# Cutting the rows of a deformable convolution kernel into five blocks instead of six

## The chip, the cores and the metric

The kernel runs on the 8 cores of one Trainium2 chip. There are four images of 64 rows by 64 columns. Each core takes half an image, with the rows of the odd halves turned upside down, so that all cores run the same program on different data, and nothing passes between them. The metric is device microseconds of the slowest core.

## The reference

Two layers follow each other. The first is a bottleneck with a deformable 3x3 convolution, the second a grouped bottleneck whose input and middle are masked in cells of 8 by 8 pixels.

```python
# layer 0
out = relu(bn1(conv2d(x, w1)))                    # 1x1, 1024 -> 256 channels
offset = conv2d(out, w_off, pad=1, bias=b_off)    # 3x3, 256 -> 18: a (dy, dx) for each of 9 taps
out = deform_conv3x3(out, offset, w2)             # below
out = relu(bn2(out))
out = relu(bn3(conv2d(out, w3)) + x)              # 1x1, 256 -> 1024
# deform_conv3x3: for each tap and pixel four corners of the moved position, weighted and summed
val = gather(y0, x0)*(wy0*wx0) + gather(y0, x1)*(wy0*wx1) + gather(y1, x0)*(wy1*wx0) + gather(y1, x1)*(wy1*wx1)
return einsum('nckhw,ock->nohw', val, w2)
# layer 1: all three convolutions in groups (4), 1x1, 3x3, 1x1
out = relu(gconv(relu(gconv(x * m1, w1)) * m2, w2)) * m2
return relu(gconv(out, w3) + x)
```

## The kernel before

**First part (to about 126 us).** The whole image goes through the first 1x1 convolution in eight tiles of 512 pixels. Each float32 matmul by layer 0's large weights is made of three matmuls on a high and a low half (`hi*hi + lo*hi + hi*lo`). The result is transposed and stored to a table in HBM, `corner_table`, in which one entry of 4 KB holds the four corners of a position (4 x 256 channels). In the same part the offsets of the first row blocks are computed (`offconv`, L474; `turn_offs`, L497; `offs_copy`, L745; on VectorE `positions`, L928, `batch_floors` and `batch_samples`), from which the entry and four weights of each pixel and tap follow.

**Second part.** A core owns 33 rows (32 and one that its neighbour half needs). `BLOCK_ROWS` (L35) cuts them into blocks; a block of r rows has 64 r pixels, `BLOCK_TILES` tiles of 128 pixels, the last of which may be a half. A *group* is one tap of one block (`GROUPS`, L78): six blocks and nine taps give 54 groups. For each tile of a group:

- GpSimd issues one indirect DMA (L451) that fetches an entry of 4 KB for each of the 128 pixels into one of `GS = 7` slots of the ring `corners`. It may do so once the tile that used the slot seven tiles earlier has been read to its end (`TILE_USED`, L447).
- ScalarE weighs a first corner into a sum (`weigh`, L783), VectorE adds the others (`interpolate`, L1037, one multiply-add of 256 channels each). A tile with an even number in its group has two sums (two corners by ScalarE, two by VectorE); one with an odd number has one sum (one by ScalarE, three by VectorE). `PARTS` (L81) splits a group into tiles 0, 1 and tiles 2, 3; ScalarE and VectorE take the parts one after another.

Then, for the group as a whole, and for each half m of the channels:

- TensorE transposes the sums into `psV` (`turn_val`, L550, two sums accumulating in place), ScalarE copies that into `valT_hi` (L796), VectorE makes the low half `valT_lo` (L1044), and TensorE runs the tap's six matmuls (`tap`, L569 to L571) over all pixels of the block into `psD`. A block has at most 512 pixels there, one bank of PSUM.

**Order.** All engines follow a list written out by hand: step s runs the nine groups of block s, and between them, at nine *positions*, what remains of earlier blocks. For block s - 1: batch norm (L807, the first read of `psD` when the block's last tap is done), the 1x1 convolution to 1024 channels (`conv3`, L592 to L597), the residual sum (`y_add`, L1066; `y_relu`), and layer 1's first convolution (`gconv1`, L616; `ga_mask`). For block s - 2 and the rows of block s - 1 that are complete: layer 1's 3x3 convolution (`gconv2`, L633; `gb_mask`), its last (`gconv3`, L669), the sum (`out_add`, L1112), the last relu (`out_relu`) and the store. I call all this the side work of a step. A 3x3 convolution needs the row below, so the rows that leave (`OUT_ROWS`, L44) lag by one: 5, 6, 6, 6, 5, 4. After the last block's taps (step `N_B`) what is left of the last two blocks runs alone: the tail.

TensorE's and VectorE's instructions are issued in this order and none passes another on the same engine.

Of the kernel before, what the change touches and what calls it, by code (L numbers as in the profile page):

```python
# [31 lines left out]
OWN = HALF + 1  # L32
N_A = IMG // ROWS

BLOCK_ROWS = [6, 6, 6, 6, 5, 4]  # L35
N_B = len(BLOCK_ROWS)
START = [sum(BLOCK_ROWS[:b]) for b in range(N_B)]
BLOCK_PX = [r * IMG for r in BLOCK_ROWS]
# [33 lines left out]
RAW = 4  # L72
XR = 5
GS = 7
SUMS = 5


GROUPS = [(h, k, BLOCK_TILES[h]) for h in range(N_B) for k in range(TAPS)]  # L78
# [58 lines left out]
def build_program(nc, x, maskr, w1, w2, w3, woff, boff, bn, gw1, gw2, gw3, consts, out):  # L137
    with ExitStack() as ctx:
# [198 lines left out]
        def position(calls, p, f, *args):  # L337
            calls.setdefault(p, []).extend(lambda a=a: f(*a) for a in args)
# [119 lines left out]
        def _(pe):  # L458
# [15 lines left out]
            def offconv(b):  # L474

                rows, px = BLOCK_ROWS[b], BLOCK_PX[b]
                if b == 0:
                    pe.wait_ge(woff_turned, 1)
                elif b != 2:
                    pe.wait_ge(offs_ready, max(1, b - 1))  # L480

                end = START[b] + rows
                tiles = range(START[b] // ROWS, min(end, HALF - 1) // ROWS + 1)
                pe.wait_ge(mid_ready, 2 * (max(STEP_OF[t] for t in tiles) + 1))
                pe.wait_ge(window_edge, 2 if end >= HALF else 1)
                bank = off_bank(b)
                last = {group: n for n, (_, _, group) in enumerate(OFF_MM)}
                for n, (m, j, group) in enumerate(OFF_MM):
                    ky, kx = j // 3, j % 3
                    lo, hi = max(0, 1 - kx), min(IMG, IMG + 1 - kx)  # L490
                    i = START[b] + ky
                    mm = pe.matmul(rows_of(bank[32 * group:32 * group + 32, 0:px])[:, :, lo:hi], woff_sb[:, m, j, :],  # L492
                                   window[:, m, i:i + rows, lo + kx - 1:hi + kx - 1],
                                   start=(m, j) in OFF_FIRST, stop=last[group] == n)
                mm.then_inc(offconv_done, 1)

            def turn_offs(b):  # L497

                pe.wait_ge(offs_ready, b + 1)
                if b:  # L500
                    pe.wait_ge(coord, CRD_READ[b - 1])
                for tile in range(BLOCK_TILES[b]):
                    mm = pe.transpose(psR[1][:, tile * P:(tile + 1) * P], offs[:, tile * P:(tile + 1) * P], ident)
                mm.then_inc(offs_turned, 1)
# [23 lines left out]
                    offconv(0)  # L528
            turn_mid(N_A - 1)
            offconv(1)  # L530
            offconv(2)
            turn_offs(1)
            offconv(3)
            turn_offs(2)
            offconv(4)
            turn_offs(3)

            def turn_val(g, m):

# [141 lines left out]
            for s in range(STEPS):  # L681
                calls = {}
                c = s - 1
                if s == 0:
                    position(calls, 0, offconv, (5,))
                    position(calls, 0, turn_offs, (4,))
                    position(calls, 1, turn_offs, (5,))
                if 2 <= s < N_B:
                    position(calls, 0, gconv2, (c - 1, range(3, 7)))
                    position(calls, 1, gconv2, (c - 1, range(7, TAPS)))  # L690
                elif s == N_B:
                    position(calls, 0, gconv2, (c - 1, range(3, TAPS)))
                if 1 <= s < N_B:
                    for m in range(KC):
                        position(calls, 1 + (m + 1) // 2, conv3, (c, m))
                    position(calls, 5, gconv1, (c, 0))
                    position(calls, 7, gconv1, (c, 1))
                    position(calls, 8, gconv2, (c, range(0, 3)))
                if 2 <= s < N_B:
                    for pair, p in enumerate((3, 6, 7, 8)):  # L700
                        position(calls, p, gconv3, (c - 1, pair))
                if s == N_B:
                    position(calls, 1, conv3, (LAST, 0), (LAST, 1), (LAST, 2), (LAST, 3))
                    position(calls, 1, gconv3, (LAST - 1, 0))
                    position(calls, 1, conv3, (LAST, 4), (LAST, 5))
                    position(calls, 1, gconv3, (LAST - 1, 1))
                    position(calls, 1, conv3, (LAST, 6), (LAST, 7))
                    position(calls, 2, gconv1, (LAST, 0), (LAST, 1))
                    position(calls, 3, gconv3, (LAST - 1, 2))
                    position(calls, 4, gconv2, (LAST, range(0, 5)))  # L710
                    position(calls, 4, gconv3, (LAST - 1, 3))
                    position(calls, 4, gconv2, (LAST, range(5, TAPS)))
                    position(calls, 5, gconv3, *((LAST, pair) for pair in range(KC // 2)))
                run_step(s, group, calls)

        @block.scalar
        def _(act):
# [51 lines left out]
                mid_relu(N_A - 1, half)  # L769
            for half in range(2):  # L770
                pixels_copy(N_A - 1, half)
            for b in range(1, 4):
                offs_copy(b)

            def weigh(g, part):
# [64 lines left out]

            for part in range(len(PARTS[0])):
                weigh(0, part)
            offs_copy(4)
            weigh(1, 0)
            for s in range(STEPS):
                calls = {}
                c = s - 1
                if s == 0:
                    position(calls, 0, offs_copy, (5,))
                if s >= 1:  # L850
                    position(calls, 0, deformed_relu, (c, 0), (c, 1))
                    position(calls, 0, deformed_high, (c, 0), (c, 1))
                if s >= 3:
                    position(calls, 0, out_relu, (c - 2, 6), (c - 2, 7))
                if s >= 1:
                    for m in range(KC):
                        position(calls, 2 + (m + 1) // 2, y_relu, (c, m))
                if 2 <= s < N_B:
                    for pair, p in enumerate((4, 7, 8)):
                        position(calls, p, out_relu, (c - 1, 2 * pair), (c - 1, 2 * pair + 1))  # L860
                if s == N_B:
                    position(calls, 6, out_relu, *((LAST - 1, m) for m in range(KC)))
                    position(calls, 8, out_relu, *((LAST, m) for m in range(KC)))
                run_step(s, group, calls)

        @block.vector
        def _(dve):
# [255 lines left out]

            for part in range(len(PARTS[0])):
                interpolate(0, part)
            positions(3)
            for s in range(STEPS):
                calls = {}
                c = s - 1
                if s == 0:  # L1130
                    position(calls, 1, positions, (4,))
                    position(calls, 2, positions, (5,))
                    position(calls, 3, batch_floors, (len(BATCHES) - 1,))
                    position(calls, 4, batch_samples, (len(BATCHES) - 1,))
                    position(calls, 8, clear_ga, ())
                if s >= 3:
                    position(calls, 0, out_add, (c - 2, 6), (c - 2, 7))
                if s >= 1:
                    position(calls, 1, deformed_low, (c, 0), (c, 1))
                if s == N_B:  # L1140
                    position(calls, 1, gb_mask, (c - 1, 0), (c - 1, 1))
                    position(calls, 1, y_add, (c, 0), (c, 1))
                elif s >= 2:
                    position(calls, 2, gb_mask, (c - 1, 0), (c - 1, 1))
                if s >= 1:
                    for m in range(2 if s == N_B else 0, KC):
                        position(calls, 2 + (m + 1) // 2, y_add, (c, m))
                if 1 <= s < N_B:
                    position(calls, 8, ga_mask, (c, 1))
                if 2 <= s < N_B:  # L1150
                    for pair, p in enumerate((4, 7, 8)):
                        position(calls, p, out_add, (c - 1, 2 * pair), (c - 1, 2 * pair + 1))
                if s >= 2:
                    position(calls, 5, ga_halo, (c,))
                if s >= 1:
                    position(calls, 6, ga_mask, (c, 0))
                if s == N_B:
                    position(calls, 7, ga_mask, (c, 1))
                if s == N_B:
                    position(calls, 7, out_add, *((LAST - 1, m) for m in range(KC)))  # L1160
                    position(calls, 8, gb_mask, (LAST, 0), (LAST, 1))
                    position(calls, 8, out_add, *((LAST, m) for m in range(KC)))
                run_step(s, group, calls)
# [81 lines left out]
```

## Time and profile before

| | us |
|---|---|
| median of 3 runs (457.12 to 467.74) | 462.5 |
| the profiled execution | 460.18 |
| its span on the slowest core, core 2 | 458.4 |
| spans of the eight cores | 446.4 to 458.4 |
| TensorE matmul busy | 414.3 (90%) |
| VectorE busy | 335.0 (73%) |
| ScalarE busy | 264.6 (58%) |
| GpSimd busy | 162.2 (35%) |

The shares are over the whole span, and its parts have different limits: before 126 us the image's first convolution and its loads, from 126 us to 430 us groups with side work, then the tail. A busy TensorE is not one at its peak, since its matmuls are pipelined and their ends modelled: the distance from one start to the next is the better measure. The share of the DMA engines counts the time of packets under way, whether they move fast or slowly.

### The profile page before, as it was taken

How to read it: one execution, taken by the hardware profiler on the slowest of the kernel's cores; microseconds unless marked ns; L12 is line 12 of the kernel's file. 1: busy time of each engine (PE TensorE's matmuls, PEld its weight loads, DVE VectorE, ACT ScalarE, POOL GpSimd, SP SyncE). 2: the span in 40 equal slices, each digit the busy share in tenths (PEclk: the TensorE clock that was granted, in tenths of full speed). 3: DMA queues.
4: the chain of work that ended last, by engine and by line, in shares of the span. 5: the costliest groups of instructions: out<-in, count | busy, mean ns of one | idle time of the engine just before them, and what ended most of it. 6: DMA issues, size and time to landing. Idle time of an engine off the chain costs nothing.

```text
span 458.4 us, 7814 instructions; the slowest of 8 cores (446.4 to 458.4 us)
## 1 busy us (share of the span) xinstructions
PE 414.3 (90%) x2745; PEld 325.7 (71%) x2745; DVE 335.0 (73%) x768; ACT 264.6 (58%) x585; POOL 162.2 (35%) x165
## 2 busy tenths in 40 slices
PE   2899999999858685599999999999999999999994
PEld 1677678787326574499767987689767986696662
DVE  1675475643056996689978999699998999799464
ACT  2465445454325555567746677668667776666344
POOL 1100000000073555458556554555444774440000
PEclk9899999999997989989999999999999999999999
DMA  7999979998578989999999999999999999992205
GB/s 178 328 329 299 318 205 296 270 241 223 137 228 276 267 292 263 322 277 285 322 294 295 273 287 281 338 276 305 307 289 288 263 249 303 280 305 86 104 2 207
DMA packets 48981, 118.99 MB, mean 260 GB/s; under 512 B 5260, under 2 KB 19980, under 8 KB 48942
## 3 DMA queue, kind: packets, MB, share of 16 engines
q0 software_dynamic: 22400, 81.27, 59.2%
q1 hardware_dynamic: 26110, 36.18, 26.4%
q10 hardware_dynamic: 432, 1.05, 1.0%
q8 instruction: 21, 0.34, 0.3%
q14 instruction: 18, 0.15, 0.1%
HBM read 101.44 MB, written 17.05 MB: 258 GB/s over the span
## 4 chain that ended last, share of the span: by engine, by line
PE 64%; DMA 12%; DVE 11%; issue 6%; ACT 5%; POOL 1%; SPq 1%; ACTq 0%; DVEq 0%; POOLq 0%
PE psV L550 9%; DMA corners<-corner_table,samples 8%; PE psD L569 6%; PE psR L633 6%; PE psD L570 5%; PE psD L571 5%; DVE val L1037 4%; PE psA L592 4%; DMA y<-in_x 3%; PE psA L597 3%; PE psA L593 3%; PE psR L492 2%; PE psR L616 2%; PE psD L519 2%; PE psD L521 2%
## 5 line engine op out<-in xcount | busy, mean ns | idle before, releaser
L451 POOL DMA_INDIRECT corners<-corner_table,samples x153 | 157.1, 1027 | 184.6 <-DVE val L1037 90.2
L1037 DVE SCALAR_TENSOR_TENSOR val<-corners,samples,val 128x256 f32<-128x256 f32 (+1 forms) x360 | 150.6, 478 | 15.8 <-ACT val L783 10.3
L783 ACT ACTIVATE val<-corners,samples 128x256 f32<-128x256 f32 (+1 forms) x252 | 111.0, 500 | 55.9 <-DMA corners<-corner_table,samples 47.9
L569 PE MATMUL psD<-valT_hi,w_hi 128*128 128x384 f32 (+2 forms) x216 | 78.9, 365 | 16.9 <-DVE valT_lo L1044 15.9
L550 PE MATMUL psV<-const_sb,val 128*128 128x128 f32 x504 | 75.5, 278 | 6.4 <-DVE val L1037 4.7
L796 ACT ACTIVATE valT_hi<-psV 128x384 fp32r<-128x384 f32 (+2 forms) x108 | 49.4, 458 | 43.5 <-PE psV L550 37.2
L892 DVE TENSOR_TENSOR x_lo<-y,x_hi 128x512 fp32r<-128x512 f32 x64 | 41.7, 687 | 41.5 <-ACT x_hi L724 41.3
L570 PE MATMUL psD<-valT_hi,w_lo 128*128 128x384 f32 (+2 forms) x216 | 70.6, 327 | 0.4 <-issue 0.4
L571 PE MATMUL psD<-valT_lo,w_hi 128*128 128x384 f32 (+2 forms) x216 | 70.5, 326 | 0.0
L550 PEld LDWEIGHTS psV<-const_sb,val 128*128 128x128 f32 x504 | 62.4, 143 | 10.8 <-issue 5.2
L1044 DVE TENSOR_TENSOR valT_lo<-psV,valT_hi 128x384 fp32r<-128x384 f32 (+2 forms) x108 | 54.1, 518 | 16.3 <-ACT valT_hi L796 11.7
L569 PEld LDWEIGHTS psD<-valT_hi,w_hi 128*128 128x128 f32 x216 | 41.2, 191 | 33.8 <-DVE valT_lo L1044 23.8
L724 ACT ACTIVATE x_hi<-y 128x512 fp32r<-128x512 f32 x64 | 35.6, 629 | 12.7 <-DMA y<-in_x 12.7
L570 PEld LDWEIGHTS psD<-valT_hi,w_lo 128*128 128x128 f32 x216 | 41.4, 192 | 0.8 <-issue 0.8
L571 PEld LDWEIGHTS psD<-valT_lo,w_hi 128*128 128x128 f32 x216 | 41.4, 192 | 0.0
L519 PE MATMUL psA<-x_hi,w_hi 128*128 128x512 f32 x64 | 26.9, 421 | 10.6 <-DVE x_lo L892 10.5
L633 PE MATMUL psR<-ga,gw_sb 64*64 64x384 f32 (+2 forms) x432 | 35.7, 454 | 0.4 <-DVE ga L1096 0.4
L592 PE MATMUL psA<-def_hi,w_hi 128*128 128x384 f32 (+2 forms) x96 | 33.2, 351 | 0.0
L593 PE MATMUL psA<-def_hi,w_lo 128*128 128x384 f32 (+2 forms) x96 | 30.6, 323 | 0.0
L821 ACT ACTIVATE y<-y,bn_shift 128x384 f32<-128x384 f32 (+2 forms) x48 | 26.4, 581 | 6.1 <-DVE y L1066 6.1
L1066 DVE SCALAR_TENSOR_TENSOR y<-psA,bn_scale,y 128x384 f32<-128x384 f32 (+2 forms) x48 | 26.5, 576 | 3.8 <-PE psA L597 3.6
L431 POOL DMA_DIRECT2D raw<-in_w x7 | 3.9, 562 | 65.1 <-DVE w_lo L887 65.1
(108 smaller groups left out, 536.0 us busy)
## 6 DMA issues: line engine op xcount, KB each, us to landing
y<-in_x SPq DMA_DIRECT2D x15, 1024.0 KB, 15.0
corner_table<-pixels SPq DMA_DIRECT2D x32, 256.0 KB, 7.4
out<-y SPq DMA_DIRECT2D x12, 384.0 KB
raw<-in_w POOLq DMA_DIRECT2D x6, 512.0 KB, 8.7
out<-y SPq DMA_DIRECT2D x8, 320.0 KB
corners<-corner_table,samples POOLq DMA_INDIRECT x153
out<-y SPq DMA_DIRECT2D x4, 256.0 KB
y<-in_x SPq DMA_DIRECT2D x3, 256.0 KB, 8.6
```

Source lines behind the costliest of these rows:

```text
L451: nc.gpsimd.indirect_dma_start(corners[0:parts, n % GS, :], None, cells, bass.IndirectOffsetOnAxis(ap=index.bitcast(U32), axis=0),).then_i ...
L550: mm = pe.matmul(psV[m][:, t * P:(t + 1) * P], val[:, g % 2, sum_of(t, corner), m * P:(m + 1) * P], ident, is_transpose=True, start=corner ...
L569: pe.matmul(psD[o][:, 0:px], w2_hi[:, m, k, chunk], hi, start=k == 0 and m == 0, stop=False)
L570: pe.matmul(psD[o][:, 0:px], w2_lo[:, m, k, chunk], hi, start=False, stop=False)
L571: mm = pe.matmul(psD[o][:, 0:px], w2_hi[:, m, k, chunk], lo, start=False, stop=last)
L592: pe.matmul(ps, w3_hi[:, k, chunk], hi[:, k, 0:px], start=k == 0, stop=False)
L593: pe.matmul(ps, w3_lo[:, k, chunk], hi[:, k, 0:px], start=False, stop=False)
L633: mm = pe.matmul(rows_of(psR[half][to:to + 64, 0:rows * IMG]), gw2_sb[part, slot, j, :], ga[part, e % 2, slot, above + ky:above + ky + row ...
L783: nc.scalar.activation(val[0:parts, g % 2, sum_of(t, corner), :], corners[0:parts, n % GS, corner * CMID:(corner + 1) * CMID], ACT.Copy, s ...
L796: nc.scalar.activation(valT_hi[:, m, 0:px], psV[m][:, 0:px], ACT.Copy).then_inc(valT_ready, 1)
L1037: v.scalar_tensor_tensor(total, corners[0:parts, slot, corner * CMID:(corner + 1) * CMID], sample(h, corner, t, k)[0:parts], total, ALU.mu ...
L1044: v.tensor_tensor(valT_lo[:, m, 0:px], psV[m][:, 0:px], valT_hi[:, m, 0:px].bitcast(F32), ALU.subtract).then_inc(valT_rest, 1)
```

## The change

The 33 rows are cut into five blocks of 6, 8, 8, 7 and 4 rows. Tiles per tap go from 3, 3, 3, 3, 3, 2 to 3, 4, 4, 4, 2: both sum to 17, with one half tile among them. There are 45 groups instead of 54. A group of four tiles needs six sums, so each buffer of `val` gets six (`SUMS`). The ring of seven slots stays. The rows that leave become 5, 8, 8, 7, 4. The offsets of the last two blocks are placed by `N_B`, at the same positions as before; the `positions(3)` that stood ahead of VectorE's first step goes, since the block before last is now the fourth.

```diff
-BLOCK_ROWS = [6, 6, 6, 6, 5, 4]
+BLOCK_ROWS = [6, 8, 8, 7, 4]
-SUMS = 5
+SUMS = 6
@@ tensor
             turn_mid(N_A - 1)
             offconv(1)
-            offconv(2)
-            turn_offs(1)
-            offconv(3)
-            turn_offs(2)
-            offconv(4)
-            turn_offs(3)
+            for b in range(2, N_B - 1):
+                offconv(b)
+                turn_offs(b - 1)
...
-                    position(calls, 0, offconv, (5,))
-                    position(calls, 0, turn_offs, (4,))
-                    position(calls, 1, turn_offs, (5,))
+                    position(calls, 0, offconv, (N_B - 1,))
+                    position(calls, 0, turn_offs, (N_B - 2,))
+                    position(calls, 1, turn_offs, (N_B - 1,))
@@ scalar
-            for b in range(1, 4):
+            for b in range(1, N_B - 2):
                 offs_copy(b)
...
-            offs_copy(4)
+            offs_copy(N_B - 2)
...
-                    position(calls, 0, offs_copy, (5,))
+                    position(calls, 0, offs_copy, (N_B - 1,))
@@ vector
                 interpolate(0, part)
-            positions(3)
...
-                    position(calls, 1, positions, (4,))
-                    position(calls, 2, positions, (5,))
+                    position(calls, 1, positions, (N_B - 2,))
+                    position(calls, 2, positions, (N_B - 1,))
```

## Rows read from the trace of the kernel before

**Rows 1.** Windows, core 2: length, five engines' busy (instructions), clock, DMA share, GB/s

```profile
145.00:194.10 49.10, 33.73 (x203) 29.97 (x201) 39.60 (x102) 27.06 (x65) 27.61 (x27) 0.97 0.92 278
194.10:242.60 48.50, 46.10 (x294) 40.56 (x298) 41.77 (x96) 33.18 (x76) 29.46 (x28) 0.96 0.96 295
242.60:294.40 51.80, 51.80 (x378) 41.85 (x370) 45.86 (x106) 35.15 (x82) 27.99 (x29) 1.00 0.96 290
294.40:343.90 49.50, 49.09 (x334) 40.23 (x330) 46.27 (x106) 35.63 (x84) 24.48 (x26) 1.00 0.99 299
343.90:391.50 47.60, 47.60 (x354) 38.20 (x350) 44.21 (x105) 33.55 (x80) 28.97 (x26) 1.00 0.96 278
391.50:430.40 38.90, 38.07 (x308) 29.60 (x300) 32.12 (x79) 23.33 (x59) 8.88 (x9) 1.00 0.65 202
430.40:458.40 28.00, 21.40 (x219) 14.28 (x217) 14.11 (x35) 12.53 (x30) 0.00 (x0) 0.99 0.29 99
```

**Rows 2.** Waits, core 2: waiter, releaser, us in all, times, longest

```profile
POOL corners L451 <- DVE val L1037: 90.2, 47, 5.9
...
ACT val L783 <- DMA corners<-corner_table,samples: 47.9, 35, 3.4
```

**Rows 3.** Chain that ended last, core 2: start, us, what

```profile
127.53 4.88 DMA corners<-corner_table,samples
```

**Rows 4.** Timeline, ScalarE, core 6: start, us, the first two blocks done

```profile
186.72 1.22 ACT L807 ACTIVATE deformed<-psD,bn_shift,bn_scale 128x384 f32<-128x384 f32 x2
231.99 1.22 ACT L807 ACTIVATE deformed<-psD,bn_shift,bn_scale 128x384 f32<-128x384 f32 x2
```

**Rows 5.** Timeline, TensorE, core 2: start, us, matmuls, one `offconv`, transposes

```profile
73.68 0.39 PE L520 MATMUL psA<-x_hi,w_lo 128*128 128x512 f32 x1
...
77.99 0.39 PE L521 MATMUL psA<-x_lo,w_hi 128*128 128x512 f32 x1
...
124.86 3.39 PE L492 MATMUL psR<-window,woff_sb 128*32 128x384 f32 x36
...
255.46 0.33 PE L569 MATMUL psD<-valT_hi,w_hi 128*128 128x384 f32 x1
...
256.32 0.34 PE L571 MATMUL psD<-valT_lo,w_hi 128*128 128x384 f32 x1
256.50 0.71 PE L550 MATMUL psV<-const_sb,val 128*128 128x128 f32 x5
256.96 0.42 PE L569 MATMUL psD<-valT_hi,w_hi 128*128 128x384 f32 x1
257.22 0.34 PE L570 MATMUL psD<-valT_hi,w_lo 128*128 128x384 f32 x1
```

**Rows 6.** Timeline, VectorE, core 2: five multiply-adds and what follows

```profile
408.96 2.06 DVE L1037 SCALAR_TENSOR_TENSOR val<-corners,samples,val 128x256 f32<-128x256 f32 x5
410.94 0.75 DVE L1044 TENSOR_TENSOR valT_lo<-psV,valT_hi 128x256 fp32r<-128x256 f32 x2
411.60 1.01 DVE L1066 SCALAR_TENSOR_TENSOR y<-psA,bn_scale,y 128x320 f32<-128x320 f32 x2
```

**Rows 7.** Groups by form, core 2: busy us, mean ns, idle before

```profile
L1044 DVE TENSOR_TENSOR valT_lo<-psV,valT_hi 128x384 fp32r<-128x384 f32 x72 | 38.7, 552 | 13.6 <-ACT valT_hi L796 9.1 <-issue 4.2
...
L1044 DVE TENSOR_TENSOR valT_lo<-psV,valT_hi 128x256 fp32r<-128x256 f32 x18 | 6.9, 416 | 1.6 <-ACT valT_hi L796 1.6
```

**Rows 8.** Timeline, TensorE, core 2: five-row `gconv2` and `gconv3` in the tail

```profile
430.59 3.46 PE L633 MATMUL psR<-ga,gw_sb 64*64 64x320 f32 x48
433.99 0.38 PE L592 MATMUL psA<-def_hi,w_hi 128*128 128x256 f32 x1
...
437.16 0.81 PE L669 MATMUL psV<-gb,gw_sb 64*128 64x320 f32 x4
437.90 0.39 PE L592 MATMUL psA<-def_hi,w_hi 128*128 128x256 f32 x1
```

**Rows 9.** Windows, core 2: a stretch of plain loads

```profile
10.00:20.00 10.00, 7.55 (x25) 5.36 (x25) 7.22 (x11) 5.22 (x9) 1.27 (x2) 0.83 1.01 331
```

## The prediction

> **What bounds the kernel now.** I read the windows first, cut where ScalarE first reads a finished block (L807), so that each window is one step [rows 1]. The reader should compare the first two. Both hold nine groups of three tiles, 27 gathers; they take 49.1 and 48.5 us, although the second has 12.4 us more TensorE work in it (46.10 against 33.73). Neither TensorE nor VectorE (39.60, 41.77) fills them; the DMA engines do, at 0.92 and 0.96. So steps 0 and 1 go at the pace of the gathers: 48.5 / 27 = 1.80 us a tile, which is 128 x 4 KB = 0.524 MB, some 292 GB/s. From 242.6 us to 430.4 us TensorE leaves next to nothing free (51.80 of 51.8, 49.09 of 49.5, 47.60 of 47.6, 38.07 of 38.9), so steps 2 to 5 are TensorE's. But in steps 2 to 4 the DMA share is 0.96 to 0.99 too and VectorE stands at 89 to 93%: three limits lie close together. In step 5 the DMA share falls to 0.65, in the last 28.0 us, the tail, to 0.29.
>
> The waits agree [rows 2]: GpSimd waited 47 times, 90.2 us, for a multiply-add to free a slot of the ring, so gathers are issued as early as seven slots allow; ScalarE still waited 35 times for entries to land. The chain of waits has a gather with little ahead of it: 4.88 us from issue to landing [rows 3]. On core 6 the first two blocks lie 231.99 - 186.72 = 45.3 us apart, the low bound for the gathers' pace: 1.68 us a tile [rows 4].
>
> **What the change does, part by part.**
>
> *Fewer, longer matmuls.* Nineteen intervals between 73.68 and 77.99 give 0.227 us for a matmul of 512 columns, five between 255.46 and 256.32 give 0.172 for 384 [rows 5]: per column nearly the same. Five transposes take 0.46 us until the next matmul, which takes 0.09 more than its like. A group of three tiles thus costs TensorE 12 x 0.172 + 2 x 0.46 + 0.18 = 3.16 us, one of four (six transposes, 0.55) 12 x 0.227 + 1.10 + 0.18 = 4.00, one of seven rows (448 columns, 0.199 between the two) 3.67. Nine groups: 28.5, 36.0, 33.0. Before: four times 28.5 and, for five rows (0.145 by the same line), 25.5; after: 28.5 + 2 x 36.0 + 33.0. That is 6.0 us less TensorE work. It pays only where TensorE sets the pace.
>
> *A fourth tile in VectorE's share.* A group of three tiles has seven multiply-adds; one of four has ten, since tile 3 has one sum, hence three. Over all taps 360 become 378 (ScalarE's 252 become 234). Five take 1.98 us, 0.396 each; two `valT_lo` of 256 columns 0.66, 0.33 each [rows 6]. By form `valT_lo` grows 0.136 us per 128 columns [rows 7]: 0.466 at 384, 0.602 at 512, 0.534 at 448. Nine groups cost VectorE 9 x (7 x 0.396 + 2 x 0.466) = 33.3 us, with four tiles 46.5, with seven rows 45.3.
>
> *The steps after.* Step 0 is unchanged.
> Step 1 (8 rows, side work of the same six-row block 0): 36 gathers at 1.80 us = 64.7 us. VectorE: 46.5 + (41.77 - 33.3) = 55.0; TensorE at most 36.0 + 17.6 = 53.6. The gathers bind. Bounds: core 6's pace, 60.4; step 0's (49.1 / 27), 65.5. I take 64.7 for 48.5: **+16.2**.
> Step 2 (8 rows): 64.7 us of gathers, and the first stores of results (five rows, 1.3 MB, as before). What these cost is not in the trace by itself: between nothing and the 3.3 us by which step 2 exceeded step 1. TensorE: 36.0 + 21 to 27 of side work, about 61; VectorE 46.5 + at most 1.25 x 12.6 = 62. Bounds 61 and 68; I take 66.5, since gathers and stores together are nearest to what binds: **+14.7**.
> Step 3 (7 rows; side work of eight) replaces steps 3 and 4. TensorE: 33.0 + 20.6 x 1.32 (0.227 / 0.172) = 60.2. VectorE: 45.3 + 13.0 x 1.25 = 61.5. DMA: 31.5 full tiles x 1.80 = 56.6, and stores of eight rows, at most 8 / 5 x 3.3: 61.9. All three end within 2 us, and in a fixed order no engine makes up for another's wait: if VectorE keeps the idle share that it had in the old step 3 (49.5 / 46.27), 65.8. Bounds 61.5 and 65.8; I take 64 for 49.5 + 47.6: **-33.1**.
>
> *The last step and the tail.* TensorE is alone the limit there [rows 1]. The last block keeps its four rows, but the block before it has seven instead of five, and eight rows leave instead of six. `conv3`: 48 matmuls x 0.055 = 2.6 us. `gconv2`: 48 records of 320 columns take 3.40 us, 0.071 each, and 128 columns more are 0.028: 72 records, 2.0 us. `gconv3`: four records take 0.74 us, 16 grow by 1.2 [rows 8]; `gconv1`, 16 records too, I take at the same price, 1.2. Together 7.0 in proportion, 5.5 if a third of each is fixed: I take **+6.5** on 38.9. In the tail 48 records of `gconv2` and 16 of `gconv3` grow by 1.4 and 1.2; the latter may hide behind VectorE. Bounds 1.4 and 2.6, I take **+2.4**. There the last gather has long landed and nothing else can move up.
>
> *Costed at nothing.* Ahead of the first tap stand 23 rows of `offconv` in both. VectorE's `positions(1)` now waits for two blocks of eight rows instead of six, 4 / 6 x 3.39 = 2.3 us later [rows 5], behind the second gather's landing at 132.4 us [rows 3], before which no sum can start; without that cover it costs 2.3 us. The removed `positions(3)` is three small instructions, the added sums of `val` take no time.
>
> **The sum.** Against the profiled execution, 460.18 us (span 458.4): 460.2 + 16.2 + 14.7 - 33.1 + 6.5 + 2.4 = 466.9. Put plainly: 6 us of TensorE work are saved where gathers and VectorE take over, and the larger second-last block leaves 9 us more for the end, where TensorE works alone. With every bound low it is 452, with every bound high 471. The median of the runs shown, 462.5, lies 2.3 us higher than the profiled execution.
>
> **The rivals.**
>
> *A: the gathers have room.* For it: plain loads moved 331 GB/s [rows 9], the gathers 278 to 299. At 331 a tile takes 1.58 us: step 1 57.0, step 2 about 61.6 (VectorE), step 3 62: 180.6 instead of 195.2, and 452.3 us in all. Against it: step 1 had spare time on TensorE and VectorE before and did not go faster than step 0, with a full ring. The Trainium skill (DMA: Bandwidth & Descriptors, Specifications) puts the limit of one core's share of HBM at about 358 GB/s; no window here reaches it. By it a tile would take 1.46 us, step 1 would be VectorE's at 55.0 and the whole 450.3.
>
> *B: the ring starves.* Slower. Seven slots are 2.3 groups of three tiles but 1.75 of four. Tiles are then consumed in pairs, and a pair's second tile needs a slot of the pair three before it. In between lie six tiles, 10.8 us, into which must go the pair's five multiply-adds and a first weighing (2.5 us), two issues (29.46 / 28 = 1.05 each [rows 1]) and a flight of 4.88 at best: 9.5 us. Where VectorE's side work ahead of a pair is longer than the 1.3 us left, the DMA engines run dry. It averages 16.2 / 9 = 1.8 us in the old step 3 scaled up; 0.5 us lost in each of 27 groups is 13.5, and 480. For it: the 90.2 us [rows 2]. Against it: the loop was six to seven tiles before, too, and the DMA share stayed at 0.92 to 0.99.
>
> *C: TensorE's saving arrives whole.* If steps 1 to 3 lost 6 us against before and the end cost only 6.9, the time would be 461, no change. Rows 1 speak against it in step 1.
>
> **How the numbers follow.** Some 2% is what a measurement of this kernel can tell from no change. My forecast, a small loss around 467, range 460 to 471: 0.55. A: 0.12. B: 0.23. C: 0.10. Slower by over 2% (above 469.4 on this basis): most of B and a fifth of the forecast, 0.32. Faster: half of A, 0.06. The rest, 0.62, within 2%. The range for 8 in 10 runs from 454 into B, 478.
>
> **What would show it.** The starts of L807 on the slowest core: after step 0, spacings of about 65, 66, 64 and 45 us, then a tail of 30. Step 1 near 36 times the old pace per tile, with ScalarE waiting for entries, shows that the gathers bind; 57 or less shows A. GpSimd waiting for multiply-adds while the DMA share falls under 0.9 in steps 1 to 3 shows B. In step 3 VectorE should be over 93% busy. The forecast fails if step 1 and 2 together take under 122 us, or if the last step and the tail grow by less than 5.

## The result, and the profile after

The change makes the kernel slower: 482.7 us, 1.052 times the time before, with an interval of 1.048 to 1.057. The forecast was 466.9 us, which is 466.9 / 460.2 = 1.015 of its basis; it had put a loss of over 2% at 0.32. About 16 us are to be explained. The profile shown is of a later execution of the same changed kernel, `a_again` below (481.7 us in its median, span 479.9 on the slowest core). In some executions the cores of one die ran longer and at a lower clock than the rest: the times and ratios given here are of executions without that, and no line of a trace is of such a core.

The windows of the changed kernel, core 4, cut where ScalarE starts `deformed` (now L804; step 0 from the first tap) as in [rows 1], with the same columns: steps 0 to 3, the last step, the tail.

```profile
144.70:196.50 51.80, 35.88 (x205) 31.43 (x203) 40.36 (x102) 28.06 (x66) 28.13 (x29) 0.93 0.93 288
196.50:266.50 70.00, 57.74 (x312) 45.27 (x316) 54.33 (x122) 39.15 (x85) 39.66 (x36) 0.93 0.87 266
266.50:337.10 70.60, 64.73 (x379) 44.90 (x372) 60.21 (x133) 42.15 (x92) 38.09 (x37) 1.00 0.95 275
337.10:405.50 68.40, 64.70 (x360) 46.19 (x356) 58.97 (x128) 40.42 (x88) 37.29 (x35) 0.95 0.85 256
405.50:449.90 44.40, 43.97 (x307) 31.43 (x300) 35.10 (x77) 25.22 (x58) 8.40 (x9) 1.00 0.55 187
449.90:479.90 30.00, 23.67 (x220) 14.30 (x218) 15.47 (x36) 13.73 (x30) 0.00 (x0) 0.97 0.32 115
```

Set the lengths beside the forecast's: 49.1, 64.7, 66.5, 64, 45.4 and 30.4, together 320.1. Measured are 335.2, 15.1 more. The end came as worked out (44.4 and 30.0). What is too long is 2.7 us in step 0 and 5.3, 4.1 and 4.4 us in the three steps of four-tile groups. There neither TensorE nor VectorE fills its step, and the DMA engines moved 256 to 275 GB/s where they had moved 278 to 299 [rows 1, steps 1 to 4].

Waits of the changed kernel, core 4, in the columns of [rows 2]:

```profile
POOL corners L451 <- DVE val L1034: 107.0, 52, 5.1
ACT val L780 <- DMA corners<-corner_table,samples: 83.8, 51, 4.8
...
PE psV L547 <- DVE val L1034: 31.2, 18, 8.1
PEld psV L547 <- DVE val L1034: 29.2, 23, 3.2
```

GpSimd waits somewhat longer for a slot (90.2 before), ScalarE 36 us longer for entries to land (47.9 before), and TensorE now waits 31 us for sums (4.7 before). So gathers go out later and land later, with less moved in between. The chain of waits of the same core, from step 2, shows the round (start, us, what):

```profile
266.20 6.54 DMA corners<-corner_table,samples
...
273.24 0.89 ACT val L780 x2
274.12 0.49 ACT valT_hi L793
274.62 0.02 issue
274.64 0.69 DVE valT_lo L1041
275.33 1.59 DVE val L1034 x4
...
277.69 0.93 POOL corners L451
...
278.93 1.03 POOL corners L451
...
281.13 7.63 DMA corners<-corner_table,samples
...
291.36 1.98 DVE val L1034 x5
293.34 1.32 DVE y L1063 x2
294.66 0.80 DVE y L1109 x2
295.45 1.59 DVE val L1034 x4
...
297.82 6.13 DMA corners<-corner_table,samples
```

A gather flies, ScalarE weighs, VectorE writes a `valT_lo` and sums, GpSimd issues, the next gather flies: no engine's work fills the time, the round does. From flight to flight it took 281.13 - 266.20 = 14.93 us, then 16.69, when two `y_add` and two `out_add` (1.32 and 0.80) stood between a pair's sums and the next pair's. GpSimd issued eight gathers in each of the two, so a tile took 1.87 and 2.09 us instead of 1.80. After 276.92 it issued two gathers; the third, whose flight the chain follows, had to wait once more, for the next pair's sums (timeline of GpSimd, same core):

```profile
281.13 0.94 POOL L451 DMA_INDIRECT corners<-corner_table,samples  x1 [1.17 <-DVE val L1034]
...
293.73 0.94 POOL L451 DMA_INDIRECT corners<-corner_table,samples  x1 [2.49 <-DVE val L1034]
```

These lines hold the loop that the prediction weighed under B. A pair's second gather (266.20, 281.13) lands, the pair is summed, and the slot of its first tile takes the second gather of the pair three further on, six tiles later (277.69, 293.73). That took 11.49 and 12.60 us, while six tiles at the old pace take 10.8.

### The profile page after: what moved, and what is told of

It is laid out like the page before. It is cut to its first block, busy times and chain, and to the rows that moved or that the text cites. A ratio compares the mean times of both kernels' runs of the same rounds, so it can differ in the third digit from the quotient of the medians.

```text
span 501.4 us, 6989 instructions; the slowest of 8 cores (468.9 to 501.4 us)
## 1 busy us (share of the span) xinstructions
PE 419.8 (84%) x2413; PEld 304.0 (61%) x2413; DVE 336.9 (67%) x740; ACT 252.0 (50%) x528; POOL 166.1 (33%) x165
## 4 chain that ended last, share of the span: by engine, by line
PE 38%; DVE 19%; issue 10%; DMA 10%; ACT 9%; another core or an unknown queue 9%; POOL 3%; SPq 1%; ACTq 0%; POOLq 0%; DVEq 0%
DVE val L1034 9%; DMA corners<-corner_table,samples 7%; PE psV L547 5%; ACT val L780 4%; PE psR L630 4%; DMA y<-in_x 3%; DVE valT_lo L1041 3%; PE psD L566 3%; POOL corners L451 3%; PE psD L568 2%; PE psD L567 2%; PE psD L519 2%; ACT valT_hi L793 2%; PE psD L521 2%
## 5 line engine op out<-in xcount | busy, mean ns | idle before, releaser
L793 ACT ACTIVATE valT_hi<-psV 128x512 fp32r<-128x512 f32 (+3 forms) x90 | 46.6, 519 | 102.1 <-PE psV L547 56.5
L1041 DVE TENSOR_TENSOR valT_lo<-psV,valT_hi 128x512 fp32r<-128x512 f32 (+3 forms) x90 | 52.0, 592 | 57.1 <-ACT valT_hi L793 45.2
L566 PE MATMUL psD<-valT_hi,w_hi 128*128 128x512 f32 (+3 forms) x180 | 73.9, 411 | 15.9 <-DVE valT_lo L1041 9.5
L568 PE MATMUL psD<-valT_lo,w_hi 128*128 128x512 f32 (+3 forms) x180 | 66.3, 368 | 0.0
L567 PE MATMUL psD<-valT_hi,w_lo 128*128 128x512 f32 (+3 forms) x180 | 66.2, 368 | 0.0
L721 ACT ACTIVATE x_hi<-y 128x512 fp32r<-128x512 f32 x64 | 35.6, 627 | 13.6 <-DMA y<-in_x 13.6
L630 PE MATMUL psR<-ga,gw_sb 64*64 64x512 f32 (+3 forms) x360 | 38.5, 511 | 2.5 <-issue 2.0
L589 PE MATMUL psA<-def_hi,w_hi 128*128 128x512 f32 (+3 forms) x80 | 30.3, 383 | 0.1
L519 PE MATMUL psD<-x_hi,w_hi 128*128 128x512 f32 x64 | 26.4, 413 | 2.4 <-DVE x_lo L889 2.1
L1063 DVE SCALAR_TENSOR_TENSOR y<-psA,bn_scale,y 128x512 f32<-128x512 f32 (+3 forms) x40 | 25.1, 649 | 4.8 <-PE psA L594 4.8
L590 PE MATMUL psA<-def_hi,w_lo 128*128 128x512 f32 (+3 forms) x80 | 27.9, 354 | 0.0
```

The source lines that it names most:

```text
L519: pe.matmul(banks[m][:], w1_hi[:, k, chunk], hi, start=k == 0, stop=False)
L566: pe.matmul(psD[o][:, 0:px], w2_hi[:, m, k, chunk], hi, start=k == 0 and m == 0, stop=False)
L567: pe.matmul(psD[o][:, 0:px], w2_lo[:, m, k, chunk], hi, start=False, stop=False)
L568: mm = pe.matmul(psD[o][:, 0:px], w2_hi[:, m, k, chunk], lo, start=False, stop=last)
L630: mm = pe.matmul(rows_of(psR[half][to:to + 64, 0:rows * IMG]), gw2_sb[part, slot, j, :], ga[part, e % 2, slot, above + ky:above + ky + row ...
L793: nc.scalar.activation(valT_hi[:, m, 0:px], psV[m][:, 0:px], ACT.Copy).then_inc(valT_ready, 1)
```

## Experiments

The theories, formed on this result. **1**: the ring of seven slots is too short for groups of four (rival B). **2**: longer groups couple TensorE, ScalarE and VectorE, whatever the ring holds. **3**: VectorE's 18 further multiply-adds are the bound.

### One slot more, one kernel each

`a_ring8` gives the changed kernel eight slots. The room comes from letting `deformed` and the scratch of the batches share memory, which are not in use at one time:

```diff
-GS = 7
+GS = 8
...
-        deformed = sb("deformed", [P, MC, PIX], group=late)
-        batch_scratch = sb("batch_scratch", [P, 7 * BATCH_TILES[-1] * NOFF], group=late)
+        both = sb("both", [P, PIX + max(PIX, 7 * BATCH_TILES[-1] * NOFF)], group=late)
+        deformed = both[:, 0:MC * PIX].rearrange("p (m n) -> p m n", m=MC)
+        batch_scratch = both[:, PIX:PIX + 7 * BATCH_TILES[-1] * NOFF]
```

> The changed kernel with one slot more in the ring of gathered entries: eight slots are 2.0 groups of four tiles, seven were 1.75. Theory 1 (the ring is too short for groups of four, so that the DMA engines run dry): the steps of eight, eight and seven rows get a good part of their lost 12 to 15 us back, the time falls to 470-477 us, the DMA share of these steps rises from 0.86-0.92 to 0.93 or more, and TensorE's wait for multiply-adds ahead of its transposes shrinks. Theory 2 (longer groups couple the engines: transposes, copy to the high half, low half and taps follow one another whatever the ring holds): 481-485 us, and only GpSimd's wait is shorter. Theory 3 (VectorE's 18 further multiply-adds are the bound): 481-485 us, with VectorE busy over 0.93 of steps 2 and 3.

`a_again` is the changed kernel itself, on the same chip.

> The changed kernel as it is, for a profile beside the others on the same chip. All theories: 482-486 us. Theory 1: DMA share 0.86 to 0.92 in the steps of eight, eight and seven rows, GpSimd waiting about 100 us in all for multiply-adds.

Measured: `a_again` 481.7 us, 1.050 of before (1.037 to 1.064); `a_ring8` 466.3 us, 1.017 (1.004 to 1.029), better than theory 1 had it (470 to 477). One slot is worth 15.4 us. Windows of `a_ring8`, its slowest core (5), steps 0 to 3 and the last:

```profile
147.60:197.80 50.20, 36.32 (x205) 32.66 (x203) 39.76 (x102) 27.84 (x66) 26.70 (x27) 0.90 0.91 283
197.80:261.20 63.40, 54.49 (x328) 42.08 (x332) 54.52 (x122) 38.85 (x85) 41.41 (x37) 1.00 0.95 305
261.20:324.70 63.50, 62.33 (x360) 44.34 (x356) 60.16 (x133) 42.23 (x92) 38.22 (x35) 1.00 0.96 302
324.70:390.00 65.30, 62.10 (x363) 44.05 (x358) 58.94 (x128) 40.10 (x87) 37.86 (x34) 1.00 0.92 273
390.00:434.50 44.50, 44.07 (x307) 31.46 (x300) 35.07 (x77) 25.32 (x58) 7.49 (x8) 1.00 0.50 173
```

The steps of four-tile groups fall from 70.0, 70.6 and 68.4 us to 63.4, 63.5 and 65.3, with the same instructions in the same order; the DMA engines move 305 and 302 GB/s in the first two, at shares of 0.95 and 0.96 (0.92 in the third, where 0.93 was expected). VectorE's work is unchanged (54.52, 60.16, 58.94). ScalarE's wait for entries falls to less than a third:

```profile
POOL corners L452 <- DVE val L1035: 83.6, 46, 5.9
ACT val L781 <- DMA corners<-corner_table,samples: 25.7, 25, 6.4
```

Theories 2 and 3 had the time at 481 to 485; both fall as the main cause. The edit moves two buffers as well, but the runs below that leave memory alone point the same way.

### Fewer and more slots in the kernel before

`b_ring5` and `b_ring8` change one number of the kernel before (the diff is that of the first):

```diff
-GS = 7
+GS = 5
```

> The kernel before with five slots instead of seven: 1.67 groups of three tiles, near the 1.75 groups of the changed kernel; blocks, multiply-adds and matmuls stay as they were. Theory 1 (ring): each of its five steps of three-tile groups loses 3 to 5 us, 477-488 us, with a DMA share under 0.92. Theories 2 and 3 (coupling of longer groups, VectorE): little, under 1%, 463-468 us.

> The kernel before with eight slots instead of seven: 2.67 groups of three tiles. Theory 1: the ring of seven held already most of what the DMA engines can use (share 0.92 to 0.99), so 0 to 1% faster, 460-465 us. Theories 2 and 3: no change, 463-467 us. If it is faster by over 1.5%, the old kernel starved too, and the pace of 1.80 us a tile on which the forecast rests was that of the ring and not that of the DMA engines.

Measured: `b_ring5` 502.0 us, 1.094 (1.082 to 1.105); `b_ring8` 1.003 (0.995 to 1.010), no difference that shows. Windows of `b_ring5`, its slowest core (6), steps 1 to 4:

```profile
199.90:255.80 55.90, 47.40 (x314) 40.76 (x318) 41.90 (x95) 32.63 (x76) 24.88 (x26) 0.97 0.85 249
255.80:313.90 58.10, 53.76 (x362) 42.43 (x354) 45.98 (x106) 34.87 (x83) 25.04 (x27) 0.97 0.85 261
313.90:372.80 58.90, 53.47 (x350) 41.77 (x350) 46.71 (x107) 35.43 (x85) 26.23 (x28) 0.97 0.82 255
372.80:430.90 58.10, 51.38 (x350) 40.91 (x346) 42.99 (x102) 32.76 (x81) 26.17 (x26) 0.94 0.80 226
```

A short ring alone, with blocks and matmuls as they were, makes the loss and its signs: DMA shares of 0.80 to 0.85 and steps 6 to 11 us longer than [rows 1] has them. Theory 1 had the sign and the place; its size (477 to 488) was too small.

From these runs the round can be sized: slots times the time per tile, where the ring holds the pace. Groups of three with five slots: 55.9 / 27 x 5 = 10.4 us. Groups of four with seven: 70.0 / 36 x 7 = 13.6. The pace in `a_ring8` is 63.4 / 36 = 1.76 us a tile, at which seven slots cover 12.3 us and eight cover 14.1. The round of three fits into seven, the round of four does not, and fits into eight. The pairs make the one slot count for more: with seven, a pair's second gather waits for the first tile of the pair three before, six tiles back; with eight, for the second tile of the pair four before, eight tiles back.

That fits the 15.4 us of `a_ring8` and the nothing of `b_ring8`. The ring of seven was not wholly free before either: on core 3 of `b_ring8` the gathers moved 322 and 323 GB/s in steps 0 and 1 (45.6 / 27 = 1.69 us a tile in step 1) against 278 and 295 [rows 1]. No gain in the time shows, as the steps after are TensorE's there too (busy 49.90 of 49.90 us and 51.00 of 51.00).

### The order inside a pair

`a_tile_by_tile` keeps seven slots and frees the pair's first slot earlier, after two of the pair's five multiply-adds instead of four; `b_tile_by_tile` makes the same edit in the kernel before, and `a_ring8_tile_by_tile` and `b_ring8_tile_by_tile` have it with eight slots:

```diff
-    return [(t, 0) for t in reversed(tiles)] + [(t, 2) for t in tiles if two_sums(t)]
+    return [(t, corner) for t in tiles for corner in ([0, 2] if two_sums(t) else [0])]
...
-    work = [[(t, 1, 0), (t, 3, 2)] if two_sums(t) else [(t, 1, 0), (t, 2, 0), (t, 3, 0)] for t in reversed(tiles)]
-    return [w[i] for i in range(3) for w in work if i < len(w)]
+    work = [[(t, 1, 0), (t, 3, 2)] if two_sums(t) else [(t, 1, 0), (t, 2, 0), (t, 3, 0)] for t in tiles]
+    return [c for w in work for c in w]
```

> The changed kernel, seven slots, with another order inside a pair of tiles: each tile is weighed and summed on its own, the one that lands first comes first. The slot of a pair's first tile comes free after two of the five multiply-adds instead of four, 0.8 us earlier, and its weighing no longer waits for the second tile. Theory 1 (the ring is too short, and what counts is how early a slot comes free): 468-478 us. Theory 2 (coupling of longer groups): 481-485 us. A cost against both: the multiply-adds of one sum now follow one another directly and each waits for the one before; if that shows, VectorE's multiply-adds get longer than 0.4 us each or have idle time between them, and the time is 484-492 us.

> Eight slots and the order tile by tile together. Theory 1: with 2.0 groups in the ring little is left to gain in the steps of eight, eight and seven rows (62 to 66 us each, TensorE busy for about 60 to 64 of them), 462-468 us; the last step (44.5) and the tail (29.9) stay, so it does not get below 459. Theory 2: as the eight slots alone, 466-469 us.

> The kernel before with the order tile by tile. Theory 1: its ring of 2.33 groups held enough, so -1 to +1%, 456-466 us. Theory 2: no change, 460-465 us. The order's own cost (multiply-adds that wait for one another) would show here as over 466 us.

> The kernel before with eight slots and the order tile by tile, the version that could beat both. Theory 1: both edits let gathers start earlier, but only steps 0 and 1 are bound by gathers, so 0.5 to 2% faster than before, 451-458 us. If the ring of seven was no limit at all for groups of three: the same as the order alone, 0.99 of before.

Measured: `a_tile_by_tile` 475.4 us, 1.027 (1.019 to 1.035): about half of the loss is back without a slot more. With eight slots the order adds nothing: 1.018 (1.005 to 1.031) beside 1.017, 468.4 us where theory 1 had 462 to 468. The kernel before: 0.992 (0.987 to 0.996) with the order alone, 0.997 (0.992 to 1.001) with eight slots too, where theory 1 had 0.5 to 2% off: both within 1% of before, so no version was found that beats both kernels by more than about that. The group of multiply-adds by line, in `a_again` (core 4) and then in `a_tile_by_tile` (core 3), and a pair's five in the timelines of the two:

```profile
L1034 DVE SCALAR_TENSOR_TENSOR val<-corners,samples,val 128x256 f32<-128x256 f32 (+1 forms) x378 | 155.7, 476 | 3.7 <-issue 2.0
```

```profile
L1034 DVE SCALAR_TENSOR_TENSOR val<-corners,samples,val 128x256 f32<-128x256 f32 (+1 forms) x378 | 168.2, 480 | 6.0 <-ACT val L780 0.7
```

```profile
275.25 2.06 DVE L1034 SCALAR_TENSOR_TENSOR val<-corners,samples,val 128x256 f32<-128x256 f32 x5
```

```profile
273.97 2.31 DVE L1034 SCALAR_TENSOR_TENSOR val<-corners,samples,val 128x256 f32<-128x256 f32 x5
```

The order has its cost: the 378 multiply-adds keep VectorE 168.2 us instead of 155.7. One takes as long as before (480 ns, 476), but two of a pair's five now add to the sum that the one just before them wrote, and start later behind it. That it pays nevertheless with seven slots, and no more with eight, is again what theory 1 says.

### Half of every gather

`a_half_bytes` and `b_half_bytes` leave out half of every gather, the lower two corners, and show what the engines need when the gathers cost little:

```diff
-                        corners[0:parts, n % GS, :], None, cells,
+                        corners[0:parts, n % GS, 0:CELL], None, cells,
```

and the two readers of `corners` take column `corner % 2` in place of `corner`, so that the upper corners' values stand for the lower ones'. The results are not those of the convolution; instructions, slots and waits are as they were.

> The changed kernel with half of every gather left out: 2 KB instead of 4 KB a row are read, and the lower two corners take the values of the upper two; every instruction, slot and wait is as before. Theory 1 (ring of seven with a flight of 4 to 5 us a tile): the flight shrinks, seven slots suffice, the steps of eight, eight and seven rows fall to what TensorE and VectorE need, 57-64 us each, the time to 450-464 us. Theory 2 (the engines wait for one another whatever the gathers do): over 475 us.

> The kernel before with half of every gather left out (2 KB instead of 4 KB a row; the lower two corners take the values of the upper two); all instructions, slots and waits as before. It shows what the engines alone need per step. With the changed kernel's half-byte run (steps of 57, 63.4 and 62.5 us, then 44.5 and 30) it tests the forecast's sum for TensorE, 6.0 us less work: if that saving is real, this kernel's span is 4 to 8 us longer than 441.5 us, the shortest of the other run's cores. If longer matmuls save nothing, the spans agree within 2 us.

Windows of `b_half_bytes` and then of `a_half_bytes`, core 5 in both (spans 439.9 and 441.5 us), all steps and the tail:

```profile
138.90:180.80 41.90, 33.25 (x203) 29.98 (x201) 39.29 (x102) 27.27 (x65) 28.17 (x28) 0.96 0.61 167
180.80:225.70 44.90, 43.69 (x294) 38.58 (x298) 41.40 (x95) 32.51 (x76) 29.04 (x29) 1.00 0.59 163
225.70:275.60 49.90, 49.90 (x354) 41.08 (x350) 45.68 (x106) 34.89 (x82) 26.54 (x27) 1.00 0.58 159
275.60:326.50 50.90, 50.90 (x357) 40.99 (x350) 46.39 (x106) 35.79 (x84) 25.81 (x28) 1.00 0.60 165
326.50:374.10 47.60, 47.60 (x354) 38.20 (x350) 43.99 (x103) 33.33 (x80) 27.13 (x26) 1.00 0.59 160
374.10:412.10 38.00, 37.61 (x307) 29.48 (x300) 32.12 (x79) 23.08 (x59) 8.74 (x9) 1.00 0.36 111
412.10:439.90 27.80, 21.44 (x219) 14.32 (x217) 14.11 (x35) 12.58 (x30) 0.00 (x0) 0.95 0.29 101
```

```profile
140.30:184.30 44.00, 32.48 (x205) 28.82 (x203) 39.91 (x102) 27.97 (x67) 27.53 (x26) 1.00 0.55 155
184.30:241.10 56.80, 53.12 (x316) 41.83 (x320) 54.15 (x122) 38.66 (x86) 41.27 (x36) 1.00 0.59 165
241.10:304.50 63.40, 62.55 (x372) 44.76 (x368) 60.39 (x133) 41.85 (x92) 38.86 (x38) 1.00 0.60 166
304.50:367.00 62.50, 61.99 (x366) 44.10 (x362) 58.86 (x128) 39.83 (x88) 37.44 (x34) 1.00 0.55 163
367.00:411.50 44.50, 44.07 (x307) 31.50 (x300) 35.21 (x77) 25.27 (x59) 8.50 (x9) 1.00 0.31 101
411.50:441.50 30.00, 23.61 (x219) 14.24 (x217) 15.39 (x36) 13.72 (x30) 0.00 (x0) 0.97 0.32 115
```

With cheap gathers seven slots suffice for groups of four too (56.8, 63.4 and 62.5 us, 57 to 64 expected; the span, 441.5, even lies below the 450 to 464 expected), and the excess over the kernel before is gone but for 1.6 us: theory 2 falls as the cause of it. The other expectation missed. The kernel before was to be 4 to 8 us longer and is 1.6 us shorter (the medians of cores 4 to 7 lie at 439.6 to 440.8 us in its six executions, at 440.3 to 442.4 in those of the changed kernel), though TensorE's saving is there: from step 1 on it is busy 251.1 us in the one and 245.3 in the other, 5.8 us less. It reaches the end in small part only. In step 1 VectorE is now the busiest (54.15 of 56.8), and TensorE idles 3.7 us instead of 1.2, so that 259.1 us after step 0 become 257.2, only 1.9 less; and step 0 is 2.1 us longer. Even with gathers to spare, the change gains nothing here.

## Why the prediction was wrong, step by step

- **The weighing of rival B, that the ring is no worse off: wrong, and the cause.** The forecast took the old pace of a tile over to groups of four and gave B 0.23. B had its place and its price (13.5 us; one slot is worth 15.4). What failed is the length of its loop: 9.5 us against the 10.8 of six tiles, so 1.3 to spare. There was nothing to spare. From the trace's records of issues, landings and multiply-adds, as means of each core (a few tenths rough, since some landings are not recorded), the loop took 10.5 to 11.0 us in steps 0 and 1 of the kernel before, and 11.2 to 11.8 in steps 1 and 2 of `a_again`; 36 tiles at 11.8 / 6 us are 71, and core 4 measured 70.0 and 70.6.
- The term that was mis-sized is the flight. It was put at 4.88 us, that of a gather with little ahead of it [rows 3]; the means are 6.6 to 7.1 before and 6.2 to 6.8 after, and further on the same chain of the kernel before has 8.35, 5.00, 10.14 and 10.53. The two issues, put at 2.1 us, were too much: from a freed slot to the start of the issue, where a flight begins to count, 0.9 to 1.1 pass.
- The term that grew with the change is the one from a landing to the freed slot: 2.6 to 3.1 us before, 3.8 to 4.1 after, put at 2.5. In both kernels ScalarE's `valT_hi` and VectorE's `valT_lo` of the group ahead stand between weighing and sums in a group's last part. That part was a lone tile with two multiply-adds, and is now a pair with five. Chain of the kernel before, core 2:

```profile
177.36 10.14 DMA corners<-corner_table,samples
...
188.00 0.49 ACT val L783
188.49 0.38 ACT valT_hi L796
188.90 0.56 DVE valT_lo L1044
189.45 0.79 DVE val L1037 x2
```

- From landing to the freed slot these are 190.24 - 187.50 = 2.74 us for the lone tile; the pair in the chain of the changed kernel, the second of its group, has 276.92 - 272.74 = 4.18. In `a_again` the means are 4.2 to 4.7 us for such second pairs and 3.4 to 3.7 for the first pairs; what else lengthens the first ones was not taken apart. "The loop was six to seven tiles before, too" was true, and no argument: that loop was already full. The coupling that theory 2 named is thus inside the loop, and eight slots cover it.
- The Trainium skill (DMA: Bandwidth & Descriptors, Anatomy of one DMA — SWDGE (gpsimd) path) fits the time of one transfer issued by GpSimd as 2.0 us and its bytes at 436 GB/s, an estimate of 3.2 us for a tile here. The chains have 4.88 us with little ahead [rows 3] and 6.13 to 7.63 in the round, so the measurement decides.
- **"Step 0 is unchanged": wrong by 2 to 3 us.** 51.8 for 49.1, and 44.0 for 41.9 with half bytes. The half-byte run shows that some 2 us of it are not the ring's; with eight slots it is 50.2, so a part is. That its last positions already weigh, sum and transpose the first four-tile group would explain it; no run took that apart.
- **Steps 1 to 3 (64.7, 66.5, 64): the sums hold once the ring does.** With eight slots 63.4, 63.5 and 65.3 came out, 192.2 for 195.2. The forecast's total of 466.9 is what that kernel measures (466.3), with some luck: in the lines shown, its first part and step 0 are 2.6 and 1.1 us longer than the forecast has them, its steps 1 to 3 and its end 3.0 and 1.3 shorter. In step 3 VectorE was to be over 93% busy; with half bytes it is 58.86 of 62.5, 94%, and TensorE (61.99) is ahead of it; in the changed kernel it is 86%, because both wait.
- **The last step and the tail (+6.5, +2.4): right.** 44.4 and 30.0 against 45.4 and 30.4. The last step is 44.5 with eight slots and with half bytes too, against 38.0 with half bytes before: the larger second-last block costs TensorE about 6.5 us there, whatever the gathers do.
- **TensorE saves 6.0 us: right as work (5.8), and rightly not counted as time.** Rival C falls with it. Rival A falls as a forecast of this kernel: step 1 took 70.0 us, not 57.0. That gathers have some room is true (up to 323 GB/s over a step with eight slots), but no step shown here reached 331.
- **The signs named for B.** GpSimd's wait rose (107.0 for 90.2), and the DMA share fell under 0.9 in steps 1 and 3 (0.87, 0.85), not in step 2 (0.95, yet at 275 GB/s). ScalarE's wait for entries, 47.9 to 83.8, was the clearer sign. Neither of the signs named for the forecast's own failure came: both looked for faster steps 1 and 2 or a shorter end.

The small rest of `a_ring8` over before is 1.7%. In the lines shown its end is 7.6 us longer than [rows 1] has it and its steps 0 to 3 are 4.1 shorter than the old steps 0 to 4; the part before the first tap is 2.6 longer, and that varies from core to core. No run took the rest apart by itself.

## What to carry to other kernels

A ring is sized by its round, from one slot's gather to the next gather into it, and not by its bytes: multiply the slots by the pace the transfers should keep, and compare that with flight, first use, last use and issue, each at its typical and not its shortest duration, and with the other work that the engines do between them. When the unit that frees slots grows (here a pair in the place of a lone tile behind the copies), the round grows, and the ring has to grow with it. And look at who is bound in each stage: work taken off TensorE bought little where VectorE came next, while the last stages, where TensorE is alone, paid in full for the larger block handed to them.

## What the hardware showed unexpectedly

- The granted clock fell after waits of TensorE. In step 1 it was 0.93 of 2.4 GHz with seven slots and 1.00 with half bytes: three stretches (198.0 to 201.4, 238.9 to 242.3, 262.8 to 266.2) ran at 0.50, that is 1.2 GHz. TensorE had waited 3.28, 2.34 and 2.56 us just before them, for `deformed` once and for sums twice; after a wait of 2.69 us that ended at 223.23 the clock stayed at 1.00. TensorE was busy 57.74 us in the step instead of 53.12: here a starved TensorE was a slower one, too.
- The DMA share is no measure of bytes moved: 0.95 stands beside 275 GB/s in the changed kernel's step 2, 0.96 beside 302 GB/s with eight slots.
- The order of two independent sums matters on VectorE: a pair's five multiply-adds take 2.06 us when they alternate between sums and 2.31 when two of them directly follow the one whose sum they read, (2.31 - 2.06) / 2 = 0.125 us more for each of the two.
